# Four layers of graph attention: operations placed turn by turn on VectorE, GpSimd or ScalarE, and score rows spread by transfers within SBUF

**Profile.** How to read it: one execution, slowest core, us unless ns; L and a number is a source line. 1 busy time by engine, 2 the same in 40 slices (tenths; PEclk the granted TensorE clock), 3 DMA queues, 4 the chain that set the end, 5 groups by cost and what they waited for, 6 DMA issues and landing times.

```text
span 315.1 us, 7344 instructions; the slowest of 8 cores (307.9 to 315.1 us)
## 1 busy us (share of the span) xinstructions
PE 275.3 (87%) x2492; PEld 242.8 (77%) x2492; DVE 275.1 (87%) x1031; ACT 255.5 (81%) x882; POOL 193.2 (61%) x303
## 2 busy tenths in 40 slices
PE   1799769999899999999999998999999999964651
PEld 1698759888788987988988897889898878863440
DVE  2558659699999999999999999999999999989752
ACT  1658646789987989799989897899789999987960
POOL 3657857742547986846898658764754156575232
PEclk9999959999999999999999999999999999979755
DMA  6994896100000011000000000000000000000001
GB/s 139 267 202 107 177 228 172 67 0 3 1 2 2 1 40 41 0 0 3 3 1 2 1 2 2 1 3 0 2 25 28 1 2 2 25 27 2 25 25 50
DMA packets 16740, 13.24 MB, mean 42 GB/s; under 512 B 2240, under 2 KB 16704, under 8 KB 16704
## 3 DMA queue, kind: packets, MB, share of 16 engines
q1 hardware_dynamic: 16704, 12.79, 16.2%
HBM read 11.21 MB, written 1.57 MB: 41 GB/s over the span
## 4 chain that ended last, share of the span: by engine, by line
DVE 46%; PE 32%; ACT 9%; DMA 5%; POOL 5%; issue 2%; SPq 1%; POOLq 0%; DVEq 0%; ACTq 0%
PE psum L2739 12%; DVE LG L1742 8%; PE psum L2760 7%; DVE psum L1736 6%; PE psum L2814 4%; DVE LA L1684 3%; DVE LA L1692 3%; ACT LG L961 3%; DMA stage<-w_qk 3%; DVE sd L1717 3%; DVE PTG L1746 2%; DMA LG<-w_qk 2%; PE psum L2732 2%; PE psum L2787 2%; DVE sdR L1729 2%; PE psum L2779 2%
## 5 line engine op out<-in xcount | busy, mean ns | idle before, releaser
L961 ACT ACTIVATE LG<-LG,neg_max 128x128 f32<-128x128 f32 x192 | 74.5, 398 | 1.1 <-DVE neg_max L1742 1.0
L372 POOL TENSOR_TENSOR prod<-th,vec 128x384 f32<-128x384 f32 x32 | 34.3, 1091 | 28.7 <-ACT th L947 28.6
L1742 DVE CUSTOM_DVE_ANT_0 LG<-psum,LG 128x128 f32<-128x128 f32 x192 | 43.5, 284 | 0.3 <-ACT LG L956 0.3
L2814 PE MATMUL psum<-idf,LG 128*128 128x128 f32 x192 | 30.9, 296 | 8.8 <-DVE hv L1714 3.7
L961 ACT ACTIVATION_READ_ACCUMULATOR LG<-LG,neg_max 128x1 f32 x192 | 37.8, 197 | 0.0
L930 ACT ACTIVATE LA<-LA,neg_max 128x128 f32<-128x128 f32 x96 | 37.2, 396 | 0.3 <-DVE neg_max L1684 0.2
L1736 DVE COPY_PREDICATED_SCALAR psum<-no_edge,no_edge_score 128x512 f32 x48 | 34.3, 741 | 1.3 <-PE psum L2810 1.1
L2814 PEld LDWEIGHTS psum<-idf,LG 128*128 128x128 f32 x192 | 24.3, 153 | 12.3 <-DVE hv L1714 4.0
L956 ACT ACTIVATE LG<-psum 128x512 f32<-128x512 f32 x48 | 28.0, 595 | 4.6 <-DVE psum L1736 4.1
L394 POOL TENSOR_TENSOR ey<-ey,hG 128x384 f32<-128x384 f32 x16 | 18.1, 1132 | 18.9 <-DVE ey L1755 18.8
L2760 PE MATMUL psum<-hT_hi,w_hi 128*128 128x256 f32 x144 | 27.3, 299 | 2.5 <-DVE hT_lo L1677 2.3
(11 more groups left out here) (114 smaller groups left out, 839.6 us busy)
## 6 DMA issues: line engine op xcount, KB each, us to landing
vec<-vecs SPq DMA_DIRECT2D x12, 192.0 KB, 7.4
stage<-w_hg SPq DMA_DIRECT2D x8, 288.0 KB, 6.1
stage<-w_vf SPq DMA_DIRECT2D x6, 288.0 KB, 6.6
x<-x SPq DMA_DIRECT2D x8, 192.0 KB, 5.9
out<-x SPq DMA_DIRECT2D x8, 192.0 KB, 1.9
stage<-w_qk SPq DMA_DIRECT2D x6, 192.0 KB, 7.0
LG<-w_qk SPq DMA_DIRECT2D x4, 192.0 KB, 5.8
PTG<-w_qk SPq DMA_DIRECT2D x2, 192.0 KB, 5.9
```

The source lines that it names most:

```text
L372: last = pool.tensor_tensor(prod[:, i, :], th[:], vec_row(2 + i, n // B), ALU.mult)
L961: last = act.activation(head, head, ACT.Exp, scale=-1.0, bias=neg_max[:, 1, a:a + 1], accum_out=den[:, a:a + 1])
L1742: last = dve.tensor_tensor_reduce(head, bank(f"z{q}", n)[:, a % 4 * N:(a % 4 + 1) * N], head, -1.0, HUGE, ALU.add, ALU.min, neg_max[:, 1, ...
L2814: last = pe.transpose(bank(f"gpt{q}", n)[:, a * N:(a + 1) * N], LG[:, (4 * q + a) * N:(4 * q + a + 1) * N], idf[:])
```

**Old kernel.**

| | before |
|---|---|
| median of 3 timed runs | 317.41 us (316.98 to 337.31) |
| the profiled execution | 317.2 us |
| span of its slowest core (7) | 315.1 us |
| spans of the other cores | 307.9 to 315.0 us |
| busy, of the span: TensorE | 275.3 us (87%) |
| VectorE | 275.1 us (87%) |
| ScalarE | 255.5 us (81%) |
| GpSimd | 193.2 us (61%) |
| chain that ended last, by engine | VectorE 46%, TensorE 32%, ScalarE 9%, DMA 5%, GpSimd 5% |

**Reference program.**

```python
h = relu(layernorm(x))                       # M
probs = softmax(q(h) @ k(h).T / 8 + where(adj, 0, -9e15))
x = x + (probs @ v(h)) @ Wf + bf
h0 = relu(layernorm(x))                      # G
h = h0 @ W; th = tanh(h)                     # 12 heads of 32
attn = (th @ w_src) + (th @ w_dst).T         # 128 x 128 scores per head
attn = where(adj, leaky_relu(attn, 0.2), -999)
f = elu(softmax(attn) @ h + b)
gate = sigmoid(h0 @ H_w.T + H_b)
x = x + gate * f + (1 - gate) * h0
```

**Modification.** Three things are changed together. The operations of the 16 turns are no longer tied to one engine each: for many kinds, some turns are on VectorE and others on GpSimd or ScalarE. The rows of sdR are spread by four small transfers within SBUF for each turn, where VectorE's product did it; the selector is written into sdR once, at the start, and each turn overwrites only the rows of the scores. The lists of all engines and of the transfers have a new order, and PSUM banks and semaphores are assigned anew. The matmuls and their number stay.

How many operations of a kind each engine has:

| operation | VectorE | GpSimd | ScalarE |
|---|---|---|---|
| g_sdR | 16 to 0 | | |
| p_norm | 16 to 5 | 0 to 11 | |
| rest_weights | 16 to 7 | 12 to 21 | |
| round_weights | | 7 to 15 | 21 to 13 |
| gpt_copy | 20 to 13 | | 28 to 35 |
| qe | 0 to 14 | | 48 to 34 |
| z_small | 0 to 4 | | 48 to 44 |
| m_h | 0 to 8 | 16 to 8 | |
| g_prod (halves) | 0 to 7 | 32 to 25 | |
| less_h; mix_in | 0 to 4; 0 to 2 | 16 to 12; 16 to 14 | |
| g_hi3; g_rest1 | 16 to 5; 16 to 4 | 0 to 11; 0 to 12 | |
| g_mid3; g_rest2; g_sd3 | 0 to 3; 0 to 4; 0 to 3 | 16 to 13; 16 to 12; 16 to 13 | |
| g_shift; m_var | 16 to 5; 16 to 2 | 0 to 11; 0 to 14 | |
| g_sdT | 0 to 8 | | 16 to 8 |
| g_hi; m_hi; gc_copy | 0 to 4; 0 to 3; 0 to 3 | | 16 to 12; 16 to 13; 16 to 13 |

The core of the diff:

```diff
-        sdT = sb("sdT", [ROWS, 2, N], BF16)
+        sdT = sb("sdT", [ROWS, 2, 2, N], BF16)
...
         @block.sync
+            def spread_rows(n):
+                b = n % 2
+                for a in range(4):
+                    sp.dma_start(sdR[4 + a:ROWS:8, b, a, :], sdT[4 + a:ROWS:8, b, 1, :]).then_inc(spread[b], 16)
...
+            sp.wait_ge(s["g_sdT_ACT"], 2)
+            spread_rows(2)
+            load_weights("v0", 1)
+            load_weights("h1", 1)
+            load_row(5, 1)
+            load_row(0, 1)
+            sp.wait_ge(s["g_sdT_ACT"], 3)
+            spread_rows(3)
...
         @block.gpsimd
-            def g_prod(n):
-                for i in range(2):
-                    last = pool.tensor_tensor(prod[:, i, :], th[:], vec_row(2 + i, n // B), ALU.mult)
-                last.then_inc(s["g_prod"], 1)
+            def g_prod(i, n):
+                pool.tensor_tensor(prod[:, i, :], th[:], vec_row(2 + i, n // B), ALU.mult).then_inc(s["g_prod_POOL"], 1)
+            def p_norm(n):
+                for i in range(MH):
+                    last = pool.tensor_scalar(LA[:, i * N:(i + 1) * N], LA[:, i * N:(i + 1) * N], rden[:, i:i + 1], 0.0, ALU.mult, ALU.add)
+                last.then_inc(s["p_norm_POOL"], 1)
...
         @block.scalar
-            def g_sdT(n):
-                act.activation(sdT[:, n % 2, :], part_rows(n)[:, 0, :], ACT.Copy).then_inc(s["g_sdT"], 1)
+            def g_sdT(n):
+                act.activation(sdT[:, n % 2, :, :], part_rows(n), ACT.Copy).then_inc(s["g_sdT_ACT"], 1)
...
         @block.vector
+            def setup_sdR(n):
+                for b in range(2):
+                    last = dve.tensor_copy(sdR[:, b, :, :], sel[:].unsqueeze(2).broadcast_to([ROWS, 4, N]))
+                last
+            def qe(j, n):
+                c, pair, at = QK_CHUNK[j], n // 4, n % 2 * 2
+                q = c < KC
+                dve.tensor_scalar(QKT[:, c, at * N:(at + 2) * N], bank(f"qk{j}", n)[:, 0:2 * N], MD ** -0.5 if q else 1.0,
+                                  q_bias8[:, pair, c:c + 1] if q else cols[:, pair, c:c + 1], ALU.mult, ALU.add).then_inc(s["qe_DVE"], 1)
-            def g_sdR(n):
-                dve.tensor_tensor(sdR[:, n % 2, :, :], part_rows(n)[:, 1, :].unsqueeze(1).broadcast_to([ROWS, 4, N]),
-                                  sel[:].unsqueeze(2).broadcast_to([ROWS, 4, N]), ALU.mult).then_inc(s["g_sdR"], 1)
+            def less_h(n):
+                dve.tensor_tensor(ey[:], ey[:], hG[:, n % HELD, :], ALU.subtract).then_inc(s["d_DVE"], 1)
+            def mix_in(n):
+                dve.tensor_tensor(x1[:, n % B, :], ey[:], x1[:, n % B, :], ALU.add).then_inc(s["x2_DVE"], 1)
...
         @block.tensor
-                pe.matmul(bank(f"z{q}", n), sdT[rows, n % 2, :], sdR[rows, n % 2, :, :].rearrange("p a n -> p (a n)"), start=True, stop=True).then_inc(s[f"z_ps{q}"], 1)
+                pe.matmul(bank(f"z{q}", n), sdT[rows, n % 2, 0, :], sdR[rows, n % 2, :, :].rearrange("p a n -> p (a n)"), start=True, stop=True).then_inc(s["z_ps"], 1)
```

**After the run.** New time over old: 1.029, so slower.

| | before | after |
|---|---|---|
| median time, timed side by side | 317.2 us (the mean of two runs, 316.98 and 317.41) | 326.28 us (324.92 to 328.15) |
| span of the slowest core, profiled | 315.1 us | 323.5 us |
| busy TensorE / VectorE | 275.3 / 275.1 us | 276.2 / 272.7 us |
| busy ScalarE / GpSimd | 255.5 / 193.2 us | 244.6 / 210.0 us |

After over before is 1.029, with a 95% interval of 1.019 to 1.039.

What follows compares the result with a forecast made beforehand. The prediction took VectorE, full from 80 to 280 us, as the bound, with TensorE close behind. It summed 317.4 - 10 (VectorE) - 2 (start and end) + 4 (transfers, GpSimd queues) = 309.5 us, between 300 and 318.

Steps and rivals of the forecast that it cites:

- +4 us for transfers and queues: Each graph's score chain: transfer lands in 1.9 us against the product's 0.68, mostly covered; with GpSimd queues, 4 us added.
- The worry that the transfers queue behind weight loads: In the score chains, some of the new transfers queue behind weight loads, which land in about 6 us.
- VectorE is left 10 us lighter: On VectorE, 47 us of work leaves and about 37 us comes, taking 10 us off the time.
- What leaves it: Off VectorE: the product 10.8 us, p_norm 12.7, weight rests 8.4, gpt_copy 4.7, small operations about 11; together 47 us.
- What comes onto it: Onto VectorE: qe, m_h, g_prod halves, other 384-column operations, sdT copies, z_small and small ones, about 37 us.
- A change pays by about what it takes off VectorE: Mid-kernel, 80 to 280 us, VectorE is full, so its relief is the gain until TensorE holds.
- start and end: Last less_h and mix_in on VectorE gain 1 us, the first graphs' layer norms about as much; 2 us off.
- The way to the other side that the prediction named: GpSimd delays scores or p_norm, transfers arrive late, TensorE waits 1 us more in most graphs: 323 us; slower had 0.12.
- TensorE as the second wall: Mid-kernel, TensorE is close behind VectorE at 36.7 to 39.6 of 40 us, over 90% busy, and allows little more.

**Why the prediction was wrong.**

The prediction was 309.5 us, with a range of 300 to 318 and 0.12 for slower; measured were 326.28 us, 2.9% slower than before.

**Main cause.** Each of the 16 turns spreads its score rows by four transfers that one queue issues one after the other, 0.75 us apart, and the last lands 1.85 us after its issue. The score matmul so comes 4.2 us after the copy of the rows, where VectorE's product had needed 0.69 us. TensorE waited for them in 14 of the 16 turns, 16.0 us in all (1.1 us each time; by estimate, then, other work covered some 3 us of the 4.2), and VectorE waited 19.0 us for TensorE's score matmuls. With one of the four transfers alone, all else as changed, the kernel took 307.9 us; with one transfer that carries as many rows and bytes as the four, 307.2 us; with none, 307.7 us. (These three kernels lack rows of the scores or have them in other places; they only show what the transfers cost.) The three further issues per turn, then, cost 18 us of the 326.3 (nearer 20 by the ratios to the kernel before, 1.029 and 0.967, give or take 3 to 4), and neither one landing nor the bytes cost any. With one transfer TensorE no longer waited for it and VectorE's waits for the score matmuls fell to 2.0 us; TensorE's idle time was 32.2 us, where the changed kernel had 47.3. With VectorE's product back in their place and all placements and orders as changed, the kernel took 316.1 us, 0.993 of before.

**The step that failed: "+4 us for transfers and queues".** The prediction set the new transfer against the product as 1.9 us against 0.68, read from the output's landing time, said that other graphs' work should cover most of it, and gave the four transfers of a turn one transfer's time. The landing time was right (1.85 us against 1.9), and that other work covers one landing was right too (307.9 us with one transfer, 307.7 with none). What was left out is that SyncE's queue needs 0.71 us for each issue, so four make 3 x 0.75 + 1.85 = 4.1 us. The profile of before had a sign of it. The timeline of that queue has about 0.4 us or more for the issue of every load, at its start for example (start us, us, what):

```profile
0.72 0.43 SPq L217 DMA_DIRECT2D adj<-adj  x1
2.21 0.43 SPq L223 DMA_DIRECT2D idf<-ident  x1
3.69 0.49 SPq L228 DMA_DIRECT2D PTG<-w_qk  x1
```

The term is +18 us, not +4. The worry that the transfers queue behind weight loads was not the main point: the last load is issued at 143.2 us, and nine of the 14 waits come later.

The Trainium skill, "DMA: Bandwidth & Descriptors", section "Anatomy of one DMA — SWDGE (gpsimd) path", puts a fixed 2.0 us on a transfer issued by GpSimd, most of it until the write is confirmed. The traces here, with SyncE issuing, come out a little lower: 1.7 us for 12 KB and 1.85 us for 3 KB. The Trainium skill, "Perfetto Trace Analysis", section "DMA Optimizations", says that splitting a transfer into smaller ones may let the task complete sooner when DMA engines are idle; they were nearly idle here (DMA share 0.01 from 160 to 280 us), and yet the kernel with the split in four took 326.3 us, the one with a single transfer of the same bytes 307.2. The Trainium skill, "Perfetto Trace Analysis", section "DMA Optimizations", also proposes to balance transfers over the engines that can issue them where generating their descriptors is the bottleneck; no run here tried other engines.

**"VectorE is left 10 us lighter": also too large.** Before, VectorE was busy 275.1 us, and 272.7 after: 2.4 us lighter. What leaves it was sized right (47 us; the groups of after give 47.1). What comes onto it was put at 37 us and is about 45 by the same groups: a half of g_prod and the sum xb take 0.87 us each where the prediction counted about 0.55 for operations of 384 columns, a qe takes 0.47 and not 0.4, and the start has the 1.1 us that writes the selector into sdR. Smaller kinds make up the rest. ScalarE lost 10.9 us where about 17 were expected; GpSimd gained 16.8 us, close to the 18 expected. (The prediction's sum, 317.4 - 10 - 2 + 4, is 309.4 and not 309.5, which changes nothing.)

**"A change pays by about what it takes off VectorE": near in size by luck.** The prediction gave 10 us to VectorE's relief and 2 to start and end. Without the cost of the further issues the changed kernel stands at about 308, some 9 to 10 us under before (0.967, 0.962 to 0.972, with one transfer). But the relief was 2.4 us and not 10, and the rule does not hold between these kernels. With the product put back, VectorE is busy 8.7 us more than before (283.8 against 275.1), and the kernel is 0.7% faster and not slower. With one transfer in the product's place, VectorE's busy time is 13.9 us less than with the product (269.9 against 283.8), and the kernel gains 8.2 us (316.1 to 307.9). So most of the gain is the product's leaving VectorE, and the 0.7% are the placements and the new orders together. Which of them bring it is not shown: with the product put back TensorE is 3.3 us of busy time ahead at 40 us (32.4 against 29.1), and by 280 us the lead is gone (258.2 against 258.6).

**The way to the other side that the prediction named.** It put 323 us, with TensorE waiting some 1 us more in most turns, on weight rests that make GpSimd hold the scores back and on transfers that arrive late. The waits came out so (1.1 us in 14 turns), but from the issues. TensorE's waits for GpSimd's parts of the scores (the transposes sdT_ps) were 6.5 us in the changed kernel and 6.7 us with one transfer, so they do not explain the difference between 326.3 and 307.9 us. That GpSimd takes p_norm in six pieces (25.4 us in all) and more weight rests did not outweigh the rest of the placements; alone it was not tried.

**TensorE as the second wall.** The prediction said that TensorE allows little more. With one transfer TensorE is busy 40.00 of 40 us from 200 to 240 us and has 48% of the chain that ended last (32% before), so it is the wall there. The gain of 9 to 10 us was there all the same; whether it would have been larger with a faster TensorE no run shows.

**What to carry to other kernels.**

Count the issues of a transfer, not only its landing: n transfers in a row on one queue take (n - 1) issue times (0.75 us here) plus one landing counted from the start of the last issue, and a short VectorE operation of 0.7 us that they replace is no gain unless that whole path is covered by other work. If several small transfers belong together, shape the data so that one transfer moves them, or give the order of the consumer's work the true length of the path: one transfer of 1.9 us was free in this order, four at 4.2 us cost 18 us. No run here has a single transfer that puts all rows where they belong. When the time rises and no engine is full, read the list of waits for one cause that is handed from engine to engine.

**What the runs showed of the hardware that was not expected.**

- A transfer within SBUF with 12 rows of 256 bytes holds the queue for 0.71 us, one with 48 rows of the same size for 0.50 us: issue time does not follow the bytes. Which property of the pattern makes it shorter was not tried; the number of rows, the start row and the step differ (4 + a with step 8, 1 with step 2).
- In the kernel before with the transfers added, 14 waits of 2.7 us at the score matmul went with a granted clock of 0.875 over the slowest core, against 0.953 without them. After two of these waits the granted clock was 0.50 to 0.56 for 3 to 5 us, near the lower of its two levels, 1.2 and 2.4 GHz; TensorE's busy time rose by 23 us for the same matmuls, and the time by 19%. The changed kernel, with 14 waits of 1.1 us, kept 0.950. The Trainium skill, "TensorE: Matmul & The Clock Gate", section "What's actually happening", says that "the default state is throttled, and activity releases the throttle"; the trace agrees in kind, with 2.8 us of idle time ahead of each of the two stretches at the lower clock.
- Moving over 150 operations between engines, with a new order of all lists and VectorE 8.7 us busier than before (283.8 against 275.1), made the kernel 0.7% faster: VectorE's sum of work alone did not set the time.
